# Attention's queries and keys prepared in two halves, a slot wait moved from one exponential to the next, and a new order of all pieces

### What is the reference?

```python
x = x + 0.5 * _L0_ffn_ref(_layernorm(x))      # 16 experts of 88, two per token
x = x + _L0_attn_ref(_layernorm(x))           # mixer: convolution, scan, gelu, norm
x = x + 0.5 * _L0_ffn_ref(_layernorm(x))
x = x + 0.5 * _L1_ffn_ref(_layernorm(x))      # 8 experts of 256 and a shared one, two per token
x = x + _L1_attn_ref(_layernorm(x))           # below
x = x + 0.5 * _L1_ffn_ref(_layernorm(x))

def _L1_attn_ref(x, wq, wk, wv, out_w, out_b):        # 16 heads of 8, S = 256
    q, k, v = x @ wq.T, x @ wk.T, x @ wv.T
    q, k = _apply_rope_full(q), _apply_rope_full(k)
    ...
    scores = jnp.einsum('bhqd,bhkd->bhqk', q, k) / math.sqrt(Dh)
    scores = scores + _alibi_slopes(H)[None, :, None, None] * rel[None, None]
    scores = jnp.where(causal[None, None], jnp.float32(-1000000000.0), scores)
    attn = jax.nn.softmax(scores, axis=-1)
    out = jnp.einsum('bhqk,bhkd->bhqd', attn, v)
    ...
    return out @ out_w.T + out_b
```

### What was edited?

The projection is done for the queries and then for the keys, each with the products on the tokens' low part last (only these wait for it). Rotation, high part, low part and spreading are done per half, each with its own semaphore count. The keys' copy is split in two: VectorE copies the first 512 columns, ScalarE the rest, and the first scores wait for both. In the exponentials the wait for a free f16 slot (the weighted sum four units back) stands before the second, f16, exponential and no longer before the first. Nearly all keys of AT have new values; those of attention are shown, the others are not. The numbers of filler products stay.

```diff
...
-    "project": [137.83, 167.56],
-    "values": [157.60, 166.20],
-    "rope": [139.37, 169.10],
-    "sum": [140.71, 170.44],
-    "qkhi": [141.44, 171.18],
-    "qklo": [142.12, 172.19],
-    "spread0": [140.46, 171.61],
-    "spread1": [142.88, 172.93],
-    "shi": [143.32, 173.37],
-    "slo": [144.86, 174.47],
-    "qcopy": [145.52, 175.13],
-    "kcopy": [145.96, 175.57],
-    "first": [147.22, 148.08, 150.26, 152.66, 152.99, 156.08, 176.83, 177.69, 179.44, 182.72, 183.71, 186.09],
-    "second": [154.41, 158.67, 161.30, 161.63, 163.75, 166.64, 184.57, 187.61, 191.59, 192.58, 194.79, 196.97],
-    "exp": [155.40, 159.66, 161.76, 164.38, 166.49, 167.63, 185.56, 188.60, 192.18, 194.51, 196.35, 198.68],
-    "exphi": [157.60, 160.95, 162.68, 165.57, 167.56, 169.69, 186.48, 189.52, 193.10, 195.43, 197.76, 199.60],
-    "pv": [162.89, 168.87, 169.48, 170.09, 171.00, 172.32, 193.57, 194.18, 197.83, 199.19, 201.80, 202.44],
-    "idle_late": [152.998, 157.608, 159.538, 161.638, 164.618, 175.353, 177.698, 179.448, 181.908],
...
+    "project": [133.83, 162.42],
+    "projectk": [135.73, 164.10],
+    "values": [146.75, 166.40],
+    "rope": [135.93, 137.07, 164.52, 165.66],
+    "sum": [136.72, 138.07, 165.31, 166.44],
+    "qkhi": [137.19, 138.54, 165.78, 166.91],
+    "qklo": [137.73, 138.96, 168.44, 168.78],
+    "spread0": [136.38, 164.77],
+    "spread1": [140.35, 169.24],
+    "shi": [138.15, 141.43, 166.39, 170.10],
+    "slo": [138.58, 141.87, 169.23, 170.79],
+    "qcopy": [139.22, 169.87],
+    "kcopy": [142.51, 171.42],
+    "kcopy2": [142.51, 171.42],
+    "first": [142.97, 144.47, 146.74, 149.48, 150.47, 152.85, 171.44, 173.03, 175.92, 177.93, 178.91, 181.27],
+    "second": [150.48, 154.57, 156.32, 157.41, 160.71, 162.41, 178.92, 182.78, 186.08, 189.08, 189.40, 192.84],
+    "exp": [152.28, 155.52, 157.60, 158.54, 162.07, 162.08, 177.90, 181.67, 185.60, 188.15, 190.48, 192.34],
+    "exphi": [153.49, 157.41, 158.53, 161.13, 162.48, 164.28, 181.64, 184.66, 188.13, 190.47, 192.31, 195.17],
+    "pv": [159.04, 161.31, 164.11, 164.12, 166.41, 167.78, 186.30, 190.26, 193.70, 193.71, 196.21, 197.61],
+    "idle_late": [149.05, 156.31, 157.73, 158.38, 159.03, 167.77, 173.88, 174.53, 175.40],
...
                 act.activation(dst, src, ACT.Copy, scale=1.0 / WSCALE).then_inc(S["v_copied"], 1)
 
             def copies(q):
-                yield AT["qkhi"][q]
-                act.wait_ge(S["qk_summed"], q + 1)
-                act.activation(qks[q][:, :, 0, :], rotated(q)[:, :, 0, :], ACT.Copy).then_inc(S["part_hi"], 1)
+                for n in range(2):
+                    yield AT["qkhi"][2 * q + n]
+                    act.wait_ge(S["qk_summed"], 2 * q + n + 1)
+                    act.activation(qks[q][:, n, 0, :], rotated(q)[:, n, 0, :], ACT.Copy).then_inc(S["part_hi"], 1)
                 yield AT["qcopy"][q]
                 act.wait_ge(S["spread_ready"], 2 * q + 1)
                 act.activation(qa[q].rearrange("p j s -> p (j s)"), pair_of(q, "spread0")[:, :], ACT.Copy).then_inc(pair_sem(q, "spread0"), 1)
+                yield AT["kcopy2"][q]
+                act.wait_ge(S["spread_ready"], 2 * q + 2)
+                act.activation(ka[q][:, 2:4, :].rearrange("p j s -> p (j s)"), pair_of(q, "spread1")[:, 512:1024], ACT.Copy).then_inc(S["keys_copied"], 1)
                 for t in range(ST):
                     yield AT["maxcopy"][ST * q + t]
                     act.wait_ge(S["mT_ready"], ST * q + t + 1)
...
                         yield AT["exp"][n]
                         act.wait_ge(S["s2_ready"], n + 1)
                         wait_plo(act, n - PTRING)
-                        if n >= PRING and n not in DVE_PHI:
-                            act.wait_ge(S["pv_done"], n - PRING + 1)
                         src = pair_of(q, name)[:, :]
                         if n in DVE_PHI:
                             act.activation(pt[:, n % PTRING, :], src, ACT.Exp, scale=AD ** -0.5).then_inc(pair_sem(q, name), 1)
                         else:
                             act.activation(pt[:, n % PTRING, :], src, ACT.Exp, scale=AD ** -0.5)
                             yield AT["exphi"][n]
+                            if n >= PRING:
+                                act.wait_ge(S["pv_done"], n - PRING + 1)
                             act.activation(phi[:, n % PRING, :], src, ACT.Exp, scale=AD ** -0.5).then_inc(pair_sem(q, name), 1)
 
             both = range(NSEQ)
...
                     v = misc_of(("values", q))[:, t * P:(t + 1) * P].rearrange("p (h e) -> p h e", e=AD)
                     low(lo, v, hi, 1.0 / WSCALE, misc_sem(("values", q)) if t else None)
 
+            def rotated_low(q):
+                for n in range(2):
+                    yield AT["qklo"][2 * q + n]
+                    dve.wait_ge(S["part_hi"], 2 * q + n + 1)
+                    dve.tensor_tensor(qks[q][:, n, 1, :], rotated(q)[:, n, 0, :], qks[q][:, n, 0, :], ALU.subtract)\
+                       .then_inc(pair_sem(q, "project") if n else S["query_low"], 1)
+
             def maxima(q):
-                yield AT["rope"][q]
-                dve.wait_ge(S["qk_ready"], q + 1)
-                src = rotated(q)
-                for k, table in ((1, ropes), (0, ropec)):
-                    dst = src[:, :, 0, :] if k == 0 else rope[:, :, :]
-                    dve.scalar_tensor_tensor(dst, src[:, :, k, :], 1.0 / WSCALE, table[:, :].unsqueeze(1).broadcast_to([P, 2, SEQ]), ALU.mult, ALU.mult)\
-                       .then_inc(S["roped"], 1)
-                yield AT["sum"][q]
-                dve.wait_ge(S["roped"], 2 * (q + 1))
-                dve.tensor_tensor(src[:, :, 0, :], src[:, :, 0, :], rope[:, :, :], ALU.add).then_inc(S["qk_summed"], 1)
-                yield AT["qklo"][q]
-                dve.wait_ge(S["part_hi"], q + 1)
-                dve.tensor_tensor(qks[q][:, :, 1, :], src[:, :, 0, :], qks[q][:, :, 0, :], ALU.subtract).then_inc(pair_sem(q, "project"), 1)
+                for n in range(2):
+                    yield AT["rope"][2 * q + n]
+                    dve.wait_ge(S["qk_ready"], 2 * q + n + 1)
+                    src = rotated(q)[:, n, :, :]
+                    for k, table in ((1, ropes), (0, ropec)):
+                        dst = src[:, 0, :] if k == 0 else rope[:, n, :]
+                        dve.scalar_tensor_tensor(dst, src[:, k, :], 1.0 / WSCALE, table[:, :], ALU.mult, ALU.mult).then_inc(S["roped"], 1)
+                    yield AT["sum"][2 * q + n]
+                    dve.wait_ge(S["roped"], 2 * (2 * q + n + 1))
+                    dve.tensor_tensor(src[:, 0, :], src[:, 0, :], rope[:, n, :], ALU.add).then_inc(S["qk_summed"], 1)
                 yield AT["kcopy"][q]
                 dve.wait_ge(S["spread_ready"], 2 * q + 2)
-                dve.tensor_copy(ka[q].rearrange("p j s -> p (j s)"), pair_of(q, "spread1")[:, :]).then_inc(pair_sem(q, "spread1"), 1)
+                dve.tensor_copy(ka[q][:, 0:2, :].rearrange("p j s -> p (j s)"), pair_of(q, "spread1")[:, 0:512]).then_inc(pair_sem(q, "spread1"), 1)
                 for u in range(NU):
                     name = f"first{u}"
                     yield AT["reduce"][q * NU + u]
...
             interleave(rows(), rows_shifted(), rows_low(), first_low(), small_low(), weights_low(), tap_low(), routing(), swished(), products(), hidden(), last_low(),
                        summed(), gated_sums(),
                        *(step_sizes(q) for q in both), *(state_values(q) for q in both), *(inner_values(q) for q in both),
-                       *(masked(q) for q in both), *(mixed_inner(q) for q in both), *(values_low(q) for q in both), *(maxima(q) for q in both),
+                       *(masked(q) for q in both), *(mixed_inner(q) for q in both), *(values_low(q) for q in both), *(maxima(q) for q in both), *(rotated_low(q) for q in both),
                        *(negated(q) for q in both), *(high_probabilities(q) for q in both), *(low_probabilities(q) for q in both))
 
         @block.tensor
...
                     ins = split_product(misc_of(("values", q))[:, t * P:(t + 1) * P], lambda p: xs[p][:, cols], lambda r: wvs[:, r, :])
                 ins.then_inc(S["v_ready"], 1)
 
+            def projected(q, n):
+
+                for m, (p, r) in enumerate(((0, 0), (1, 0), (0, 1))):
+                    if r:
+                        misc_wait(pe, ("rows", A_ROWS[q]), 1)
+                    for c in (2 * n, 2 * n + 1):
+                        ins = nc.tensor.matmul(pair_of(q, "project")[:, c * SEQ:(c + 1) * SEQ], wqks[:, p, c * P:(c + 1) * P], xs[r][:, seq_cols(q)],
+                                               start=m == 0 and c == 2 * n, stop=m == 2, skip_group_check=True)
+                ins.then_inc(S["qk_ready"], 1)
+
             def attention(q):
                 k = A_ROWS[q]
                 yield AT["project"][q]
-                misc_wait(pe, ("rows", k), 1)
+                pe.wait_ge(S["r_xhi_ready"], k + 1)
```

(177 more changed lines are left out.)

### What does the profiler show before the change?

The page is one execution under the profiler, slowest core; times in us unless marked ns, Lnnn a source line. Parts: engine busy times, 40 slices in busy tenths (PEclk is TensorE's granted clock), DMA queues, the critical chain, the costliest instruction groups (busy, mean ns, idle before and its releaser), DMA issues.

```text
span 236.5 us, 6401 instructions; the slowest of 8 cores (235.3 to 236.5 us)
## 1 busy us (share of the span) xinstructions
PE 224.6 (95%) x2483; PEld 174.3 (74%) x2483; DVE 180.2 (76%) x538; ACT 148.1 (63%) x256; POOL 135.0 (57%) x148
## 2 busy tenths in 40 slices
PE   6989999999999889999999999998899999999994
PEld 2357967878686668789998997664775677989993
DVE  1589876787688888787777887986639975877875
ACT  3367428999877766375655643669511699866561
POOL 2143551697679768488656642445601099965861
PEclk9999999999999999999999999999959999999999
DMA  5998788000000005000000000000000000000000
GB/s 134 290 349 240 173 285 315 9 4 0 3 1 0 3 6 174 0 4 1 3 0 3 0 4 3 0 3 0 3 3 0 3 0 6 3 3 0 25 0 25
DMA packets 7037, 12.28 MB, mean 52 GB/s; under 512 B 2272, under 2 KB 5088, under 8 KB 6496
## 3 DMA queue, kind: packets, MB, share of 16 engines
q1 hardware_dynamic: 6144, 10.48, 14.5%
q10 hardware_dynamic: 864, 1.40, 2.2%
HBM read 11.61 MB, written 0.26 MB: 50 GB/s over the span
## 4 chain that ended last, share of the span: by engine, by line
PE 81%; DVE 9%; ACT 4%; issue 3%; DMA 2%; POOL 0%; DVEq 0%; ACTq 0%; POOLq 0%
PE set L1469 29%; PE bO L1525 14%; PE set L1564 3%; PE set L1652 3%; PE set L1656 3%; PE set L1422 2%; PE bT L1761 2%; PE set L1677 2%; DVE work_mem L1144 2%; PE set L1389 2%; PE set L1504 2%; DMA x<-x_dram 2%; PE set L1397 2%; PE set L1623 2%; PE set L1612 1%
## 5 line engine op out<-in xcount | busy, mean ns | idle before, releaser
L707 POOL TENSOR_TENSOR work_mem<-work_mem 128x512 f16<-128x512 f32 (+1 forms) x59 | 66.8, 1141 | 43.9 <-ACT work_mem L866 43.8
L857 ACT ACTIVATE work_mem<-set 128x512 f32<-128x512 f32 (+1 forms) x60 | 34.6, 578 | 27.1 <-PE set L1469 25.0
L866 ACT ACTIVATE work_mem<-work_mem 128x512 f16<-128x512 f32 (+1 forms) x60 | 36.4, 614 | 14.1 <-DVE work_mem L1144 10.0
L1144 DVE TENSOR_TENSOR work_mem<-work_mem,set 128x512 f32<-128x512 f32 (+1 forms) x53 | 35.4, 669 | 10.5 <-PE set L1469 6.4
L772 POOL TENSOR_TENSOR seq_mem<-work_mem,seq_mem 128x1024 f16<-128x1024 f32 x9 | 19.1, 2132 | 13.2 <-ACT seq_mem L947 12.7
L1525 PE MATMUL bO<-w2F1hi,work_mem 128*128 128x128 f16 x248 | 24.0, 219 | 0.1
L675 POOL TENSOR_TENSOR rstd<-vpe,neghalf 128x2 f32<-128x2 f32 x12 | 8.5, 707 | 22.0 <-DVE vpe L1032 22.0
L1205 DVE SCALAR_TENSOR_TENSOR x<-bO,rgate,x 128x128 f32<-128x128 f32 x56 | 16.9, 345 | 2.8 <-PE bO L1525 2.6
L1163 DVE TENSOR_TENSOR work_mem<-work_mem,set 128x512 f32<-128x512 f32 (+1 forms) x24 | 15.4, 640 | 3.8 <-PE set L1504 3.2
L1525 PEld LDWEIGHTS bO<-w2F1hi,work_mem 128*128 128x128 f16 x248 | 17.1, 98 | 1.3 <-DVE x L1205 0.3
L834 ACT ACTIVATE xn<-x,shift,rstd 128x128 f32<-128x128 f32 x24 | 10.5, 485 | 10.1 <-DVE shift L1046 10.1
(11 more groups left out here) (276 smaller groups left out, 592.6 us busy)
## 6 DMA issues: line engine op xcount, KB each, us to landing
conv_mem<-convw_dram SPq DMA_DIRECT2D x1, 2304.0 KB, 15.2
stage_mem<-w1g_dram SPq DMA_DIRECT2D x1, 1152.0 KB, 10.0
stage_mem<-w1u_dram SPq DMA_DIRECT2D x1, 1152.0 KB, 12.1
stage_mem<-w_dram SPq DMA_DIRECT2D x1, 1152.0 KB, 14.6
conv_mem<-spreadm_dram SPq DMA_DIRECT2D x1, 512.0 KB, 4.3
stage_mem<-w1g_dram SPq DMA_DIRECT2D x1, 448.0 KB, 9.2
stage_mem<-w1u_dram SPq DMA_DIRECT2D x1, 448.0 KB, 12.8
stage_mem<-w_dram ACTq DMA_DIRECT2D x1, 448.0 KB, 13.0
```

Source lines behind the costliest of these rows:

```text
L707: pool.tensor_tensor(ehh[1][:, g % HHDEEP, 0:w], eh[:, g % HDEEP, 0:w], ehh[0][:, g % HHDEEP, 0:w], ALU.subtract)\
L857: act.activation(eact[:, g % 2, 0:st.width], gate_of(g)[:, 0:st.width], func, scale=scale).then_inc(S["e_act_ready"], 1)
L866: act.activation(ehh[0][:, g % HHDEEP, 0:w], eh[:, g % HDEEP, 0:w], ACT.Copy).then_inc(S["e_hhi_ready"], 1)
L1144: return dve.tensor_tensor(dst, act_of(g), up, ALU.mult)
```

### What were the times without the change?

| | |
|---|---|
| median of three executions | 238.59 us |
| the profiled execution, its own time | 238.34 us |
| its span on the slowest core | 236.5 us |
| TensorE busy | 224.6 us (95%) |
| VectorE busy | 180.2 us (76%) |
| ScalarE busy | 148.1 us (63%) |
| GpSimd busy | 135.0 us (57%) |
| share of TensorE in the chain that ended last | 81% |
| share of VectorE, of ScalarE in it | 9%, 4% |

### What happened to the run time?

New time over old: 0.9877, so faster.

The changed kernel took 235.14 us (median of five executions, 234.67 to 237.22) beside 238.32 us for the kernel before on the same chip: ratio 0.9877, 95% interval 0.9838 to 0.9915, faster by 3.2 us, or 1.2%. The forecast was 235.0 us.

The account below looks back on a forecast made before the run. TensorE was taken to bound the kernel almost everywhere. Idle time 1.2 us, about half of 3.1 us low clock, key copy 0.6 and 0.3 elsewhere summed to 3.6 us gained, giving 235.0 us, between 231.5 and 239.2.

Parts of the forecast that it names:

- TensorE bounds, and only the turn has room: Whole kernel: TensorE bounds almost everywhere; a shorter chain pays only where TensorE lacks filling work, at the second sequence's head.
- halves and split copy: First sequence's head, 137 to 151 us: the halves and split key copy win little, 0 to 0.5 us.
- The low clock: Second sequence's head, 172 to 179 us: granted clock 0.55 costs 3.1 us, about half of it won back.
- the late exponential: Second sequence's head: ScalarE's 2.32 us wait delays the sixth exponential; 1.2 us of TensorE idle time goes.
- The moved wait and the order together as the cause of the early exponential: Second sequence's head: moved wait and weighted sums before the last scores start the sixth exponential up to 2.3 us earlier.
- The reordering elsewhere: All other pieces: reordering moves no work, given nothing on balance, though it widens the range.
- Key copy, 0.6 us: Second sequence's head: the keys' half copy takes about 0.65 instead of 1.23 us, worth 0.6 us.
- the sum of 3.6 us: Total gain: 1.2 us idle, about half of 3.1 us low clock, 0.6 us key copy, 0.3 us elsewhere.

### Why the time was forecast rightly and two of its reasons were not

**The main cause.** Before, at the turn from sequence 0 to sequence 1, TensorE ran dry: it stood 1.2 us in three gaps while the last exponential of sequence 0 waited 2.32 us for a weighted sum that TensorE had queued behind the next projection, and around these gaps its clock fell to the lower level, 1.2 of 2.4 GHz (the granted clock from 172 to 175 us was 0.50 to 0.75, by core). The change takes both away. The stretch from the second projection to the first scores of sequence 1 went from 12.53 to 9.35 us, 3.18 us, and the kernel from 238.32 to 235.14 us. With only the wait moved and two keys changed, and no other piece reordered and no halves, that stretch was 10.00 us, the one ahead of it 0.4 us longer, and the kernel took 236.28 us. What keeps the clock is shown for the set and not for its parts: of the eight cores the kernel before kept it on at most two, the wait moved alone on two to four, the fillers alone on three to six, by execution, and wait, fillers and the second weighted sum ahead of the last scores together on all eight in all four executions. The weighted sum moved alone was not run.

**TensorE bounds, and only the turn has room: right in the main.** The first head stayed full (6.00 of 6 and 8.00 of 8 us busy). But the forecast gave halves and split copy 0 to 0.5 us there, and the stretch from the first projection to the second got 0.78 us shorter, with the new order in it: on core 7 TensorE was busy 28.57 of 29.33 us before and 28.00 of 28.54 us after. So most of it is busy time; which pieces became shorter is open.

**The low clock, put at about half of 3.1 us: right in size.** With four filler products moved into the gap and nothing else, the stretch took 10.9 us on the four cores that kept the clock and 12.2 to 12.3 us on the four that lost it, so 1.3 to 1.4 us. With the wait moved alone it took 9.87 us on two cores and 10.9 to 11.5 us on six, so 1.0 to 1.7 us. The core that the forecast was read from, the slowest, took 13.39 us, 0.9 more than the median core, at a granted clock of 0.50 up to 178 us. Right as well was that the time would come from clock and gap together: at full clock, the kernel with the fillers in the gap needed 10.89 us, and the kernel with the wait moved 9.87 us, so that the late exponential was worth about 1.0 us (the two differ in the fillers' place as well); the forecast had 1.2.

**The two levels.** The Trainium skill says in TensorE: Matmul & The Clock Gate, "What's actually happening", that "the default state is throttled, and activity releases the throttle", with the two levels 1.2 and 2.4 GHz, and that the monitor runs free of the kernel's start. The trace agrees with both levels (0.50 and 1.00), and the free-running monitor fits that one program, with the fillers in the gap, lost the clock on four cores and kept it on four, and on other sets of cores in its other executions; that it is the reason is not shown.

**The moved wait and the order together as the cause of the early exponential: the wait's part is wrong for this kernel.** The forecast named both as one step. Alone in the old order the moved wait does it: 236.83 us. But in the changed kernel it is idle: put back, the stretch is still 9.35 us (235.76 us). The order alone, with the second weighted sum ahead of the last scores of sequence 0, has the slot free already. They are two cures for one delay, not two gains.

**The reordering elsewhere "moves no work; I give it nothing on balance": the step that failed.** It is neither nothing nor separable from the halves. With the head left whole, the new order takes 240.65 us, 2.1 more than before: ScalarE stood 3.98 us for the queries' copy, which the new order puts early, and TensorE 1.68 us behind it. The halves in the old order, with the wait and the two keys, are worth nothing either (236.41 beside 236.28 us without them). Together they bring the last 1.1 us (236.28 to 235.14): 1.2 us ahead of the turn, 0.65 in it (six products for the values, some 0.35 us, left the first for the second), and 0.8 given back behind, where TensorE has two new waits, 0.25 us for a row maximum and 0.44 us for GpSimd.

**Key copy, 0.6 us: about right at the turn.** With the whole copy and the fillers in the gap TensorE waited 0.92 us for it; splitting it and the head cut the turn by 0.47 us in the old order (10.00 to 9.53), where the stretch ahead grew by 0.42 us, and by 0.78 us in the new one (10.13 to 9.35).

So the sum of 3.6 us met 3.2 us because the turn carried nearly all; that wait and order were counted as one step kept the first miss out of the sum, and the terms around the turn, 0.8 us won and 0.8 lost, cancelled by luck. Open is also which of the moved pieces matter ahead of the turn: only whole orders were run, and the keys of the halves in the old order, and of the whole head in the new one, were set by hand; better ones could shift these two results.

### What carries over to other kernels?

Look for the point where the busiest engine waits for something that stands behind its own queue: there a wait moved to the instruction that needs the slot was worth 1.7 us, and with two pieces placed anew 2.3 us. The new order, which puts the weighted sum that frees the slot ahead of the scores that need it, did the same without moving the wait. Where two causes share a delay, take each away alone and together, as the first cure makes the second idle. An order belongs to the pieces it was made for: the same order with one chain in whole pieces cost 5.5 us, so an order and a split are judged together.

### What was not expected of the hardware?

In the profiled execution of the kernel before TensorE lost its clock on all eight cores around three gaps, the longest 0.66 us, in a stretch (169 to 172 us) where it was busy 1.82 to 2.33 of 3 us. On core 2 the clock fell at about 170.3 us, after gaps of 0.20 and 0.31 us. With the fillers in the gap, 2.49 of 3 us on most cores, four cores of one launch lost it and four did not, with the same instructions in the same order, and over ten executions the number that kept it went from three to six. With the wait moved alone six of eight lost it in the profiled execution, one with TensorE busy 2.81 of the 3 us from 169 to 172 us at full clock, while another with 2.80 kept it; so neither the gaps nor the busy share of a profile tell by themselves whether the clock will hold. For a kernel timed by its slowest core, a fall on some cores costs nearly as much as one on all.
